# Fp32r aggregation from high and low parts, exponentials in PSUM, and the last tile in two bands: an AdaLN and FFN kernel on one Trainium2 core

**Trace summary.** The page is one execution under the profiler, slowest core; times in us unless marked ns, Lnnn a source line. Parts: engine busy times, 40 slices in busy tenths (PEclk is TensorE's granted clock), DMA queues, the critical chain, the costliest instruction groups (busy, mean ns, idle before and its releaser), DMA issues.

```text
span 182.9 us, 3439 instructions
## 1 busy us (share of the span) xinstructions
PE 177.3 (97%) x1266; PEld 172.7 (94%) x1266; DVE 111.6 (61%) x386; ACT 78.6 (43%) x169; POOL 95.4 (52%) x81
## 2 busy tenths in 40 slices
PE   7899999999999999999999999999999999999983
PEld 6487999999999999999999999999999999999973
DVE  2588877776555466566555565666555565665591
ACT  3765555332323354454334553454334543553420
POOL 8595944455544345555444445555444445555380
PEclk9999999999999999999999999999999999999999
DMA  5999999311101202122221122122221121222204
GB/s 179 351 337 397 387 386 388 125 57 57 53 8 57 72 14 77 57 74 72 75 72 58 28 75 69 60 75 72 72 73 41 50 72 58 75 72 72 74 27 147
DMA packets 16880, 20.87 MB, mean 114 GB/s; under 512 B 7512, under 2 KB 8024, under 8 KB 16864
## 3 DMA queue, kind: packets, MB, share of 16 engines
q1 hardware_dynamic: 10528, 19.21, 29.0%
q10 hardware_dynamic: 6336, 1.44, 3.9%
HBM read 10.82 MB, written 8.39 MB: 105 GB/s over the span
## 4 chain that ended last, share of the span: by engine, by line
PE 94%; DVE 3%; ACT 1%; issue 0%; POOL 0%; DVEq 0%; POOLq 0%
PE ps_o L534 59%; PE ps_y L519 15%; PE ps_o L545 12%; PE ps_o L481 1%; PE ps_o L475 1%; PE ps_o L507 1%; PE ps_o L601 1%; ACT L299 1%; DVE gT_lo L399 1%; PE ps_o L560 1%; PE ps_o L515 1%; PE ps_o L540 0%; PE ps_y L489 0%; DVE g L425 0%; PE ps_y L492 0%
## 5 line engine op out<-in xcount | busy, mean ns | idle before, releaser
L215 POOL TENSOR_TENSOR xs<-xs,ab_row 128x512 f32<-128x512 f32 x32 | 40.9, 1278 | 73.7 <-ACT ab_row L261 73.7
L534 PE MATMUL ps_o<-proj_hi,y_hi 128*128 128x324 f32 x240 | 58.7, 326 | 0.0
L534 PE MATMUL ps_o<-proj_lo,y_hi 128*128 128x324 f32 x240 | 55.4, 312 | 0.0
L534 PE MATMUL ps_o<-proj_hi,y_lo 128*128 128x324 f32 x240 | 55.0, 310 | 0.0
L218 POOL TENSOR_TENSOR xs<-xs,b_base 128x512 f32<-128x512 f32 x32 | 41.6, 1300 | 4.6
L432 DVE TENSOR_TENSOR xs<-ps_o,xs 128x512 f32<-128x512 f32 x31 | 21.4, 692 | 32.1 <-PE ps_o L545 32.1
L534 PEld LDWEIGHTS ps_o<-proj_hi,y_lo 128*128 128x128 f32 x240 | 40.5, 188 | 0.0
L252 ACT CAST y_hi<-ps_y 128x512 fp32r<-128x512 f32 x31 | 18.2, 586 | 50.7 <-PE ps_y L519 50.6
L534 PEld LDWEIGHTS ps_o<-proj_lo,y_hi 128*128 128x128 f32 x240 | 39.6, 188 | 0.0
L534 PEld LDWEIGHTS ps_o<-proj_hi,y_hi 128*128 128x128 f32 x240 | 39.0, 189 | 0.1
L261 ACT ACTIVATE ab_row<-csum,abias 128x512 f32<-128x512 f32 x32 | 23.2, 726 | 28.2 <-issue 28.1
(11 more groups left out here) (100 smaller groups left out, 165.3 us busy)
## 6 DMA issues: line engine op xcount, KB each, us to landing
xs<-x_in_dram SPq DMA_DIRECT2D x32, 256.0 KB, 8.9
out_dram<-xs SPq DMA_DIRECT2D x31, 256.0 KB, 2.0
proj_raw<-proj_dram SPq DMA_DIRECT2D x4, 388.0 KB, 4.2
gT_parts<-g_parts ACTq DMA_TRANSPOSE x22, 2.3
lb_raw<-lora_b_dram SPq DMA_DIRECT2D x1, 256.0 KB, 6.2
b_base<-b_row_dram SPq DMA_DIRECT2D x1, 256.0 KB, 7.2
out_dram<-xs SPq DMA_DIRECT2D x2, 128.0 KB, 1.8
cond_sb<-cond_dram SPq DMA_DIRECT2D x1, 205.0 KB, 2.6
```

Of the source, the lines that this page charges most:

```text
L215: nc.gpsimd.tensor_tensor(xs[:, t, :], xs[:, t, :], ab_row[:, t % 2, :], ALU.add).then_inc(x_ab_done, 1)
L534: mm = nc.tensor.matmul(ps_out(t)[:, h, 0:HALF], a[:, t % 2, c, :], b[:, c, h, :], start=(m < 2), stop=(m >= 6 * C - 2), skip_group_check= ...
```

**Timings so far.**

| what | value |
|---|---|
| time, median of three runs (lowest, highest) | 184.89 us (184.65, 184.94) |
| the profiled execution: time, span of the core | 184.67 us, 182.9 us |
| busy: TensorE matmul, VectorE, ScalarE, GpSimd | 177.3, 111.6, 78.6, 95.4 us |
| chain that ended last, share of the span | TensorE 94%, VectorE 3%, ScalarE 1% |
| TensorE's granted clock, mean | 0.999 |
| chain in a middle tile: 12 projection matmuls of 324 columns | 1.79 us (0.149 us each) |
| the same: six LoRA matmuls of 256 columns | 0.71 us (0.118 us each) |
| the same: one transpose on TensorE | 0.11 us |
| timeline: TensorE's waits for g and gT_lo after 173.5 us | 0.31 + 0.21 + 0.23 us |

**Computes.**

```python
h = gelu(cond @ W0 + b0); h = gelu(h @ W1 + b1)
att = softmax(h @ W2 + b2)                              # (128, 8)
agg_w = einsum('bk,koi->boi', att, weight[..., 0])      # (128, 32, 32)
agg_b = att @ bias_k
y = einsum('boi,bih->boh', agg_w, x) + agg_b[:, :, None]
base_out = y @ W_base.T + b_base
weights = sparsemax(y @ W_router.T + b_router)          # 8 experts
hr = einsum('bsd,edr->bser', y, lora_A)
out = x + base_out + einsum('bser,bse,ero->bso', hr, weights, lora_B)
```

**Patch.** The aggregation runs in fp32r: wk comes as 96 rows (three row groups of 32, each 8 rows repeated four times), of which VectorE makes signed and high terms, and att is written as high and low parts, so that the four products of parts are rows of one contraction. Each of the three row groups holds a third of wk's columns and writes a PSUM bank of its own. The exponentials go to PSUM. The memsets of wk_sb and att go; lo_proj(1) moves behind the copy of csum, and lo_proj(3) moves to GpSimd. The second half of the projection has its router and LoRA A columns first, so that tile 31 is computed in a middle and an outer band of 324 columns each, its middle between two parts of tile 30's projection; tile 30 ends last. Tiles 28 and 29 are transposed on TensorE. Two of the last stores are cut in bands, and ScalarE issues three. Wait counts, PSUM views and names that follow from this are left out below.

```diff
+    TERMS, GROUPS = 4, 3
+    ROWS = CH * GROUPS
+    K = CH // TERMS
+    assert wk.shape[0] == ROWS
...
+    BY_DMA = range(EARLY, TILES - 4)
+    SMALL = HALF - BH
+    QUARTER = HALF // 2
+    SIDE = QUARTER - SMALL
...
-        wk_sb = sb("wk_sb", [P, wk.shape[1]])
+        wk_raw = sb("wk_raw", [ROWS, wk.shape[1]])
+        wk_signed = sb("wk_signed", [ROWS, wk.shape[1]], F32R)
+        wk_terms = sb("wk_terms", [ROWS, wk.shape[1]], F32R)
...
-        att = sb("att", [B, P])
-        attT = sb("attT", [P, B])
+        att = sb("att", [B, 2 * GROUPS, 2, K], F32R)
+        attT = sb("attT", [ROWS, B], F32R)
...
+        def ps_half(t, h):
+            return ps_out(t)[:, h, SMALL * (1 - h):SMALL * (1 - h) + HALF]
+
+        def ps_base(t):
+            return ps_out(t)[:, :, SMALL:HALF]
+
+        def ps_small(t):
+            b = 2 * out_buffer(t) * 512 + HALF
+            return ps_o_flat[:, b:b + 2 * (512 - HALF)].rearrange("p (h n) -> p h n", h=2)[:, :, 0:SMALL]
...
+        ps_mid_last, ps_outer_last = ps_out(LAST)[:, 0, 0:HALF], ps_out(LAST)[:, 1, 0:HALF]
+        ps_small_last = ps_mid_last[:, SIDE:SIDE + 2 * SMALL].rearrange("p (h n) -> p h n", h=2)
+        ps_mid_base = ps_out(LAST)[:, 0, 0:2 * (HALF - SIDE)].rearrange("p (h n) -> p h n", h=2)[:, :, 0:SIDE]
+        ps_outer_base = ps_outer_last.rearrange("p (h n) -> p h n", h=2)
...
+        def mid(row):
+
+            return row[:, QUARTER:QUARTER + 2 * SIDE].rearrange("p (h n) -> p h n", h=2)
+
+        def outer(row):
+
+            return row[:, 0:2 * (D - QUARTER)].rearrange("p (h n) -> p h n", h=2)[:, :, 0:QUARTER]
...
+        ps_ex = ps_y_all[:, 0, 136:136 + K]
...
-                    sp.wait_ge(wk_zeroed, 1)
-                    sp.dma_start(wk_sb[0:K, :], wk).then_inc(wk_in, 16)
+                    sp.dma_start(wk_raw[:, :], wk).then_inc(wk_in, 16)
...
+            sp.wait_ge(mid_done, 1)
+            sp.dma_start(mid(out_t[LAST]), mid(xs_last)).then_inc(stored, 16)
+            sp.wait_ge(half_done, 1)
+            sp.dma_start(out_t[LAST - 1][:, 0:BH], xs[:, LAST - 1, 0:BH]).then_inc(stored, 16)
...
             pool.wait_ge(zb_part, 2)
             nc.gpsimd.tensor_tensor(zb[:, :, :], zb[:, :, :], b_router.unsqueeze(1).broadcast_to([P, TILES, E]),
                                     ALU.add).then_inc(zb_done, 1)
+            lo_proj(3)
             for t in range(TILES):
                 residual(t)
...
-                elif t < LAST:
-                    hi_gT(t, ps_gT(t))
-                if t + 1 < TILES:
-                    scale_csum(t + 1)
+                scale_csum(t + 1)
+                if t not in BY_DMA:
+                    hi_gT(t, ps_gT(t), t + 1)
...
+            act.wait_ge(outer_done, 1)
+            act.dma_start(row[:, 0, 0:QUARTER], outer(xs_last)[:, 0]).then_inc(stored, 16)
+            act.dma_start(row[:, 1, BH - QUARTER:BH], outer(xs_last)[:, 1]).then_inc(stored, 16)
+            act.wait_ge(half_done, 2)
+            act.dma_start(out_t[LAST - 1][:, BH:D], xs[:, LAST - 1, BH:D]).then_inc(stored, 16)
...
-            nc.vector.memset(wk_sb[:, :], 0.0).then_inc(wk_zeroed, 1)
-            nc.vector.memset(att[:, :], 0.0).then_inc(att_zeroed, 1)
...
+            dve.wait_ge(wk_in, 16)
+            nc.vector.tensor_scalar(wk_signed[:, :], wk_raw[:, :], sign[0:ROWS], None, ALU.mult).then_inc(wk_split, 1)
+            dve.wait_ge(wk_split, 1)
+            nc.vector.scalar_tensor_tensor(wk_terms[:, :], wk_raw[:, :], is_lo[0:ROWS], wk_signed[:, :].bitcast(F32),
+                                           ALU.mult, ALU.add).then_inc(wk_split, 1)
             lo_proj(0)
...
-            dve.wait_ge(att_zeroed, 1)
-            nc.vector.tensor_scalar(att[:, 0:K], ex[:, :], rsum[:, :], None, ALU.mult).then_inc(att_done, 1)
+
+            att_hi, att_lo = att[:, :, 0, :], att[:, :, 1, :]
+            ex = ps_ex.unsqueeze(1).broadcast_to([B, 2 * GROUPS, K])
+            nc.vector.tensor_scalar(att_hi, ex, rsum[:, :], None, ALU.mult).then_inc(soft, 1)
+            dve.wait_ge(soft, 4)
+            nc.vector.scalar_tensor_tensor(att_lo, ex, rsum[:, :], att_hi.bitcast(F32),
+                                           ALU.mult, ALU.subtract).then_inc(att_done, 1)
...
                 nc.vector.tensor_copy(abias[q, :, 0], ps_abias[q].rearrange("p (t s) -> p s t", s=SPT)[:, s]).then_inc(abias_done, 1)
-            lo_proj(1)
             dve.wait_ge(agg_mm, 1)
...
-            lo_proj(3)
+            nc.vector.tensor_copy(csum_small, ps_csum_small).then_inc(csum_small_done, 1)
+            lo_proj(1)
...
+                if t == LAST - 2:
+                    route(LAST, ps_small_last, route_scratch(ps_scratch_last, HALF), LAST)
+                if t - 1 in BY_DMA:
+                    finish(t - 1)
                 if t not in BY_DMA:
                     finish(t)
-                if t - 1 in BY_DMA:
-                    finish(t - 1)
-            route(LAST - 1, ps_out(LAST - 1)[:, :, BH:HALF], route_scratch(ps_out(LAST - 1)[:, 1, :], HALF))
-            lo_gT(LAST - 2, gT[:, (LAST - 2) % 2, :])
-            route(LAST, ps_small_last, route_scratch(ps_y_all[:, LAST % 2, :], 384),
-                  in_gap=lambda: lo_gT(LAST - 1, ps_gT(LAST - 1)))
-            finish(LAST - 2)
-            lo_gT(LAST, ps_gT_last)
-            finish(LAST - 1)
+            lo_gT(LAST, ps_gT_last, LAST)
+            route(LAST - 1, ps_small(LAST - 1), route_scratch(ps_out(LAST - 1)[:, 0, :], HALF + SMALL), TILES)
+            xs_last = xs[:, LAST:TILES + 1, :].rearrange("p t d -> p (t d)")
             dve.wait_ge(x_sum_done, TILES)
+            dve.wait_ge(mid_mm, 1)
+            nc.vector.tensor_tensor(mid(xs_last), ps_mid_base, mid(xs_last), ALU.add).then_inc(mid_done, 1)
+            lo_gT(LAST - 1, ps_gT(LAST - 1), TILES)
+            dve.wait_ge(outer_mm, 1)
+            nc.vector.tensor_tensor(outer(xs_last), ps_outer_base, outer(xs_last), ALU.add).then_inc(outer_done, 1)
             for h in range(2):
                 dve.wait_ge(half_mm, h + 1)
-                xh = xs[:, LAST, h * BH:(h + 1) * BH]
-                nc.vector.tensor_tensor(xh, ps_base_last[:, h, 0:BH], xh, ALU.add).then_inc(half_done, 1)
+                xh = xs[:, LAST - 1, h * BH:(h + 1) * BH]
+                nc.vector.tensor_tensor(xh, ps_base(LAST - 1)[:, h], xh, ALU.add).then_inc(half_done, 1)
...
+            def aggregate(n, ps):
+                q, at = slice(n // 4 * CH, n // 4 * CH + CH), n % 4 * P
+                return nc.tensor.matmul(ps, wk_terms[q, at:at + P], attT[q, :], start=True, stop=True)
 
             pe.wait_ge(attT_done, 1)
-            pe.wait_ge(wk_in, 16)
-            nc.tensor.matmul(ps_abias, wk_sb[:, NG * P:], attT[:, :], start=True, stop=True).then_inc(abias_mm, 1)
+            pe.wait_ge(wk_split, 2)
+            aggregate(NG, ps_abias).then_inc(abias_mm, 1)
             for n in range(NG):
-                mm = nc.tensor.matmul(ps_agg[:, n, :], wk_sb[:, n * P:(n + 1) * P], attT[:, :], start=True, stop=True)
+                mm = aggregate(n, ps_agg[:, n, :])
...
+            pe.wait_ge(out_done, last_in_buffer(LAST - 1) + 1)
+            project(LAST - 1, 0, 3 * C)
+            transpose_g(LAST - 2, ps_gT(LAST - 2), LAST - 1)
+
+            def project_last(cols, ps, first, last):
+                for m in range(first, last):
+                    c, (a, b) = m // 3, ((y_hi, proj_hi), (y_hi, proj_lo), (y_lo, proj_hi))[m % 3]
+                    quarters = b[:, c, :, :].rearrange("p h n -> p (h n)").rearrange("p (q n) -> p q n", q=4)
+                    mm = nc.tensor.matmul(ps, a[:, LAST % 2, c, :], quarters[:, cols, :], start=(m == 0),
+                                          stop=(m == 3 * C - 1), skip_group_check=True)
+                return mm
+
+            def lora_last(ps, cols):
+                for n, (a, b) in enumerate(((gT_hi, lb_hi), (gT_hi, lb_lo), (gT_lo, lb_hi))):
+                    mm = nc.tensor.matmul(ps, a[:, LAST % 2, :], cols(b), start=False, stop=(n == 2), skip_group_check=True)
+                return mm
+
+            MID, OUTER = slice(1, 3), slice(0, 4, 3)
             pe.wait_ge(y_lo_done, LAST)
-            for m in range(3 * C):
-                c, (a, b) = m // 3, ((y_hi, proj_hi), (y_hi, proj_lo), (y_lo, proj_hi))[m % 3]
-                mm = nc.tensor.matmul(ps_small_last, a[:, LAST % 2, c, :], b[:, c, :, BH:HALF],
-                                      start=(m == 0), stop=(m == 3 * C - 1))
-            mm.then_inc(proj_mm, 1)
-
-            def base(first, last):
-                for m in range(first, last):
-                    c, n, h = m // 6, m % 6 // 2, m % 2
-                    a, b = ((y_hi, proj_hi), (y_hi, proj_lo), (y_lo, proj_hi))[n]
-                    nc.tensor.matmul(ps_base_last[:, h, 0:BH], a[:, LAST % 2, c, :], b[:, c, h, 0:BH],
-                                     start=(m < 2), stop=(m >= 6 * C - 2), skip_group_check=True)
-
             pe.wait_ge(out_done, last_in_buffer(LAST) + 1)
```

(126 more changed lines are left out.)

69 lines of the change are left out of this document (33 added, 36 removed).

**Effect.** New time over old: 0.9966, so close to no change.

| | before | after |
|---|---|---|
| time, median of nine runs each (lowest, highest) | 184.89 us (184.65, 185.78) | 184.24 us (183.89, 184.63) |
| ratio after / before | | 0.9966 (0.9952 to 0.998) |
| profiled execution: span of the core | 182.9 us | 182.4 us |
| TensorE matmul busy | 177.3 us | 175.8 us |

The kernel became 0.65 us faster. The forecast was 1.6 us: the direction is right, and less than half of the size came.

A forecast was written before the change was run, and what follows sets the result against it. The prediction took TensorE to bound the kernel nearly everywhere (94% of the span's chain of waits). It summed 184.89 - 0.65 (start) - 0.95 (end) = 183.3 us, range 182.3 to 184.6; faster 0.82.

The forecast's parts named there:

- The aggregation: Start: nine fp32 matmuls take 0.32 + 1.79 us of the chain; in fp32r about 1.0 us, so 1.1 us less.
- 0.65 us at the start: Start, net: cheaper aggregation, lo_proj(1) off the path and no 0.15 us VectorE wait for tile 1's mix, against a later att.
- 0.95 us at the end: End, net: tile 31's bands save 0.55 us, waits for g and gT_lo mostly go, less 0.2 us transposes and 0.15 us stores.
- The softmax: Start: VectorE splits wk first, two passes of about 1.2 us; with slack behind a table load, att 0.6 us late.
- The step that failed at the start: Start: the net 0.65 us won up to tile 1's mix was counted in full in the forecast time.
- the rival: Start: late wk, doubled split passes, softmax 2.5 us late, finish(0) waiting behind lo_proj(3) on GpSimd: 185.4 us; slower 0.09.
- The end up to the last sum: Tile 31 in 324-column bands: 4.15 to 3.6 us; g and gT_lo waits, 0.75 us in the table, mostly go; transposes cost 0.2 us.
- The middle tiles: Middle: matmuls and columns stay, so nothing expected but 0.11 us for each of two more transposes.
- The step that failed at the end: End: three store issues in a row on ScalarE cost 0.15 us, an estimate.

**Why the prediction was wrong.**

The kernel went from 184.89 to 184.24 us, 0.65 us faster, where 1.6 us was forecast: 0.65 us at the start and 0.95 us at the end. **What was measured comes from the end alone.** With the old start put back under the new end the kernel took 184.32 us, 0.59 us less than before in the same comparison. The new start brings nothing that can be told from zero. At the end VectorE's last sum comes 1.2 us earlier, and 0.7 us of that is lost again in the stores behind it.

**The aggregation: right in kind, its price too high.** The forecast was about 1.0 us for nine fp32r matmuls, from a spacing of 0.11 us. They take 0.60 us, 0.067 us each, with weights of 32 rows in three row groups; in fp32 they took 2.11 us.

**The softmax: mis-sized.** The forecast had att 0.6 us late. It is ready at 9.37 us instead of 8.18, 1.2 us late. wk lands at 5.75 us, the two passes that split it end at 7.1 us, and lo_proj(0), 0.82 us, still stands ahead of the bias add, which starts at 7.78 us instead of 6.21. The slack of the exponential behind its table load was eaten. The two misses nearly cancel: the projection of tile 1 starts 0.53 us earlier (16.98 instead of 17.51 us), where the sum had 0.65.

**The step that failed at the start: that an earlier TensorE stays earlier.** The 0.53 us are gone by the mix of tile 4 (27.48 us, 27.43 before). The move of lo_proj(3) to GpSimd was priced only in the rival. It delays GpSimd's residual of tile 0 from 17.84 to 18.35 us, just ahead of VectorE's lb_lo, the subtraction that makes the low part of LoRA B. Both read two tensors from SBUF, and they exclude each other: lb_lo takes 1.78 us instead of 0.72, and in every trace that has it it ends 0.55 us after the GpSimd operation does, however early it starts. The first LoRA waits 0.45 us for its weights. The projection of tile 2 then takes 1.93 instead of 1.80 us for its first 12 matmuls, the rest of the loss.

The Trainium skill, page "SBUF — State Buffer", section "SBUF: two separate sides", calls the port pair that VectorE and GpSimd share an exclusive lock, held for the whole instruction, where a VectorE operation has two SBUF inputs and GpSimd reads SBUF. The trace agrees: 1.78 us is about the 1.23 us that the GpSimd operation still had to run, and 0.55 us more.

That lb_lo beside GpSimd takes the lead is shown by the run without the subtraction lb_lo: the stretch from the projection of tile 1 to the mix of tile 3 falls from 4.84 to 4.40 us, and up to the mix of tile 4 from 10.26 to 9.71 us, which is the whole lead. Its time is 184.25 us all the same, as 0.35 us go at tile 8: a GpSimd operation starts 0.48 us behind the one ahead of it instead of 0.14 us, another VectorE operation with two SBUF inputs runs into it (0.82 instead of 0.48 us), and the LoRA of tile 8 waits 0.44 us. The run adds one instruction to GpSimd, and a fetch of GpSimd's instructions follows that late start by 0.6 us, so this second loss is likely the experiment's own; no run separates it.

Undoing the move of lo_proj(3) does not help: with lo_proj(3) put back on VectorE the kernel took 184.9 us, 0.6 us more than the kernel after. Two VectorE subtractions in a row stretch zb, the term that the routing adds, on GpSimd from 1.22 to 1.81 us; the routing of tile 0 waits for zb, and lb_lo then meets GpSimd's other residual operation; from the copy of csum to the end of lb_lo it takes 6.28 us instead of 5.79. So no run here shows an order that keeps the lead to the end; that there is none is not shown either.

**The end up to the last sum: right, a little small.** Two bands for tile 31 and its earlier routing were priced at 1.1 us without the stores (0.55 us of matmuls and 0.75 us of waits, less 0.2 us for transposes). VectorE's last sum ends 1.2 us earlier in the span. The middle tiles are unchanged but for 0.81 us of LoRA and transpose of tile 28 that moved ahead of the mix of tile 31; that mix comes 0.94 us later than before, so 0.13 us were lost on the way there, 0.05 of it by the mix of tile 4; the rest was not traced.

**The step that failed at the end: the stores.** 0.15 us were set for three issues in a row on ScalarE. From the last sum to the end it takes 3.0 us instead of 2.3, so 0.7 us are lost, and three issues in a row are not the reason: with the last store issued by SyncE, 0.06 us behind the sum, the kernel took 184.29 us. By the traces, about 0.4 us of it is a fetch of instructions.

**What to carry to other kernels.**

TensorE's share of the chain says what bounds a kernel now; before work is moved between VectorE and GpSimd, list the VectorE operations with two SBUF inputs around it and what GpSimd runs at that moment, for they shut each other out for a whole operation where GpSimd reads SBUF too. A lead won on TensorE at the start counts only where the next waits on VectorE and GpSimd come earlier too. When a kernel ends in stores, look at which queues move packets in the last microseconds: a fetch of instructions among them can be shifted by a dozen instructions. An instruction that an experiment adds shifts fetches too.

**What the runs showed of the hardware.**

In 11 of the 58 executions of kernels with this start (the kernel after and the variants that keep it; the kernel after itself in none of nine, the two variants with lo_proj(3) on VectorE in seven of 24) the mean clock was 0.991 or less; in none of 45 with the old start. Windows of the run with lo_proj(3) on VectorE, whose profiled execution was one of them (window: us, TensorE's busy share with its matmuls, granted clock, DMA share, GB/s):

```profile
8.00:9.00 1.00, 0.00 (x0) 1.00 1.02 355
9.00:10.00 1.00, 0.57 (x2) 0.76 1.03 391
10.00:11.00 1.00, 1.00 (x5) 0.50 1.00 385
...
16.00:17.00 1.00, 1.00 (x5) 0.83 1.06 399
17.00:18.00 1.00, 1.00 (x8) 1.00 1.06 389
```

TensorE does nothing from 8 to 9 us, and from about 9.5 to 16.3 us the clock stands at 0.50, its lower level of 1.2 GHz, although TensorE is busy again; then it is back at 2.4 GHz. The whole execution took 188.01 us. The profile of the kernel after shows the same idle time with the clock at 1.00 throughout, so the idle time alone does not decide it.
